# Two of eight pixel half tiles per block summed by ScalarE's accumulator output, and the memsets moved to the front of VectorE's stream

## What was changed

Of the eight half tiles of a block, numbers 2 and 6 are no longer halved by GpSimd and reduced by VectorE. ScalarE reads each of their six channels (128 x 256, float32) with a copy whose accumulator output writes the sum; the copied values go to a tile that nobody reads. The six copies of a half stand in two groups of three, at the ends of two following slots. Semaphores count the halves of the two paths apart. VectorE's memsets stand ahead of the setup instead of in its midst, and GpSimd's loop no longer begins with a wait for them: only its first `u_split` waits. Five offsets shift by one slot, and GpSimd's `hid_low` stands one slot later.

```diff
--- before.py
+++ after.py
@@ -49,12 +49,13 @@
 
 
 
+ACT_HALVES, ACT_SUMS = (2, 6), 3
 HALVE, SUM = -38, -35
 U_SLOT, UT_SLOT, W_SLOT, VAR_SLOT, PN_SLOT, PT_SLOT = -19, -18, -16, -15, -14, -12
 H2_SLOTS, STAT2_SLOT = (26, 28), 32
-XHAT_SLOTS, XT_SLOTS = (31, 32), (37, 39)
-FC1_SLOTS = (42, 43, 45, 49, 50, 52)
-FC2_SLOTS = (46, 48, 54, 56)
+XHAT_SLOTS, XT_SLOTS = (32, 33), (37, 39)
+FC1_SLOTS = (42, 43, 44, 49, 50, 52)
+FC2_SLOTS = (46, 48, 53, 56)
 V_SLOT, AV_SLOT = 5, 8
 G_LEAD = 3
 HEADS_SLOT, A_SLOT, WEIGHTS_SLOT = -30, -23, -14
@@ -102,6 +103,16 @@
 
     found = block_in(s, range(offset, offset + 2 * HPB, 2))
     return None if found is None else found[0] * HPB + found[1]
+
+
+def by_act(n):
+
+    return n % HPB in ACT_HALVES
+
+
+def halves_before(n, act):
+
+    return sum(by_act(k) == act for k in range(n))
 
 
 def image_at(s, offset):
@@ -236,6 +247,7 @@
 
 
         x_ring = sb("x_ring", [128, RING, HCH * PIX], F32)
+        unused = sb("unused", [TP, HCH, PIX], F16)
         pooled = sb("pooled", [TP, 2, NT, NCH], F32)
         u_tok = sb("u_tok", [TP, NT, 4, 16], F16)
         u_stack = sb("u_stack", [128, UBLK * BT], F16)
@@ -314,6 +326,7 @@
         x_in = [sem(f"x_in{i}") for i in range(RING)]
         x_halved = sem("x_halved")
         x_pooled = sem("x_pooled")
+        x_summed = sem("x_summed")
         u_hi_set = sem("u_hi_set")
         u_tok_set = sem("u_tok_set")
         ut_full = sem("ut_full")
@@ -376,7 +389,7 @@
         ATTN = 6
         CONSTS = 5
         WEIGHTS = 9
-        HEADS_DONE, A_DONE = 19, 25
+        HEADS_DONE, A_DONE = 20, 26
 
         block = ctx.enter_context(nc.Block())
 
@@ -385,7 +398,9 @@
         def _(sp):
             def load_x(n):
 
-                wait(sp, x_pooled, n - RING + 1)
+                if n >= RING:
+                    act = by_act(n - RING)
+                    sp.wait_ge(x_summed if act else x_pooled, halves_before(n - RING + 1, act))
                 src = d["x"][(n // 2) * TP:(n // 2 + 1) * TP, (n % 2) * HCH * PIX:(n % 2 + 1) * HCH * PIX]
                 sp.dma_start(x_ring[:, n % RING, :], src).then_inc(x_in[n % RING], 16)
 
@@ -412,7 +427,8 @@
 
             def load_class_weights():
 
-                sp.wait_ge(x_pooled, NHALF)
+                sp.wait_ge(x_pooled, halves_before(NHALF, False))
+                sp.wait_ge(x_summed, halves_before(NHALF, True))
                 for dst, src in ((a_in[:, 0, :], d["a_in_t"][0:EH, :]), (a_in[:, 1, :], d["a_in_t"][EH:EMB, :]),
                                  (a_out_early[:, :, :], d["a_out_t"][0:HID // 2, :].rearrange("(m p) n -> p m n", p=128)),
                                  (a_out_late[:, :, :], d["a_out_t"][HID // 2:HID, :].rearrange("(m p) n -> p m n", p=128)),
@@ -466,7 +482,10 @@
             def u_split(b):
 
                 sums = pooled[:, b % 2, :, :].unsqueeze(2).broadcast_to([TP, NT, 2, NCH])
-                pool.wait_ge(x_pooled, HPB * (b + 1))
+                if b == 0:
+                    pool.wait_ge(memory_set, 2)
+                pool.wait_ge(x_pooled, halves_before(HPB * (b + 1), False))
+                pool.wait_ge(x_summed, halves_before(HPB * (b + 1), True))
                 wait(pool, ut_full, b)
                 p.tensor_copy(u_tok[:, :, 0:4:2, 0:NCH], sums).then_inc(u_hi_set, 1)
                 pool.wait_ge(u_hi_set, b + 1)
@@ -513,9 +532,8 @@
                 p.tensor_tensor(hid[:, b % 2, 1, m, :], gelu32[:, n % GELU_RING, :], hid[:, b % 2, 0, m, :],
                                 ALU.subtract).then_inc(hid_set, 1)
 
-            pool.wait_ge(memory_set, 2)
             for s in range(FIRST_SLOT, LAST_SLOT):
-                chunk = block_in(s - 5, FC1_SLOTS)
+                chunk = block_in(s - 6, FC1_SLOTS)
                 if chunk is not None:
                     hid_low(MT * chunk[0] + chunk[1])
                 if block_at(s, U_SLOT) is not None:
@@ -525,7 +543,7 @@
                 if block_at(s, STAT2_SLOT) is not None:
                     normal_h(block_at(s, STAT2_SLOT))
                 n = half_at(s, HALVE)
-                if n is not None:
+                if n is not None and not by_act(n):
                     halve(n)
 
             pool.wait_ge(cls_v, CLS_SS)
@@ -550,6 +568,20 @@
                 a.activation(gelu32[:, n % GELU_RING, :], src, ACT.Gelu, bias=b1[:, m:m + 1], scale=1.0 / WSCALE)
                 a.activation(hid[:, b % 2, 0, m, :], src, ACT.Gelu, bias=b1[:, m:m + 1],
                              scale=1.0 / WSCALE).then_inc(gelu_set, 1)
+
+            def patch_sums(n, first):
+                b, i = divmod(n, HPB)
+                if first == 0:
+                    act.wait_ge(x_in[n % RING], 16 * (n // RING + 1))
+                    wait(act, pn_set, b - 1)
+                    wait(act, u_tok_set, b - 1)
+                    wait(act, x_summed, halves_before(n, True))
+                for c in range(first, first + ACT_SUMS):
+                    k = (n % 2) * HCH + c
+                    ins = a.activation(unused[:, c, :], x_ring[:, n % RING, c * PIX:(c + 1) * PIX], ACT.Copy,
+                                       accum_out=pooled[:, b % 2, i // 2, k:k + 1])
+                if first + ACT_SUMS == HCH:
+                    ins.then_inc(x_summed, 1)
 
             def copy_y_hi(b):
                 act.wait_ge(y_full, b + 1)
@@ -624,6 +656,10 @@
                 chunk = block_in(s - 1, FC1_SLOTS)
                 if chunk is not None:
                     gelu(MT * chunk[0] + chunk[1])
+                for first in range(0, HCH, ACT_SUMS):
+                    n = half_at(s - first // ACT_SUMS, SUM)
+                    if n is not None and by_act(n):
+                        patch_sums(n, first)
 
 
             act.wait_ge(y_full, NIMG)
@@ -909,31 +945,12 @@
                 dve.wait_ge(setup_v, count[0])
 
             v = nc.vector
-            dve.wait_ge(attn_in, 16 * ATTN)
-            step(v.tensor_reduce(c_sum[:, 0:1], c_raw[:, :], AX.X, ALU.add))
-            step(v.tensor_scalar(c_sum[:, 1:2], c_sum[:, 0:1], -1.0 / EMB, None, ALU.mult))
-            step(v.tensor_scalar(c_cen[:, :], c_raw[:, :], c_sum[:, 1:2], None, ALU.add))
-            dve.wait_ge(setup_p, 1)
-
-            def split_rows(dst, src, tmp):
-
-                step(v.tensor_copy(tmp, src))
-                step(v.tensor_copy(dst[0:32, :], src[0:32, :]))
-                step(v.tensor_tensor(dst[32:64, :], src[32:64, :], tmp[32:64, :], ALU.subtract))
-
-            split_rows(c_stack[:, :], g_ps[0:64, 0:EMB], setup16[:, 0:EMB])
-            step(v.tensor_copy(cct[:, 0, :], s_ps[0][:, 0:64]))
-            step(v.tensor_copy(cct[0:64, 1, :], s_ps[0][0:64, 64:128]))
-            dve.wait_ge(const_in, 16 * CONSTS)
             v.memset(u_tok[:, :, :, :], 0.0)
             v.memset(u_stack[64:128, :], 0.0)
             for stack in (c_stack, gram_stack, a_stack, mv_stack):
                 v.memset(stack[64:128, :], 0.0)
             v.memset(p_stack[64:128, 0, :], 0.0)
             v.memset(p_stack[0:64, 1, :], 0.0)
-
-            v.tensor_copy(mask_k1[:, :].rearrange("p (h t) -> p h t", h=4),
-                          mask_k0[0:K1, 0:K1].unsqueeze(1).broadcast_to([K1, 4, K1]))
             v.memset(p_tok[:, :, :, :], 0.0).then_inc(memory_set, 1)
             dve.wait_ge(memory_set, 1)
             v.memset(p_tok[:, :, 0:8:2, NCH:NCH + 1], 1.0)
@@ -942,6 +959,25 @@
             v.memset(half_c[:, :], 0.5)
             v.memset(minus_half[:, :], -0.5).then_inc(memory_set, 1)
             dve.wait_ge(memory_set, 2)
+
+            dve.wait_ge(attn_in, 16 * ATTN)
+            step(v.tensor_reduce(c_sum[:, 0:1], c_raw[:, :], AX.X, ALU.add))
+            step(v.tensor_scalar(c_sum[:, 1:2], c_sum[:, 0:1], -1.0 / EMB, None, ALU.mult))
+            step(v.tensor_scalar(c_cen[:, :], c_raw[:, :], c_sum[:, 1:2], None, ALU.add))
+            dve.wait_ge(setup_p, 1)
+
+            def split_rows(dst, src, tmp):
+
+                step(v.tensor_copy(tmp, src))
+                step(v.tensor_copy(dst[0:32, :], src[0:32, :]))
+                step(v.tensor_tensor(dst[32:64, :], src[32:64, :], tmp[32:64, :], ALU.subtract))
+
+            split_rows(c_stack[:, :], g_ps[0:64, 0:EMB], setup16[:, 0:EMB])
+            step(v.tensor_copy(cct[:, 0, :], s_ps[0][:, 0:64]))
+            step(v.tensor_copy(cct[0:64, 1, :], s_ps[0][0:64, 64:128]))
+            dve.wait_ge(const_in, 16 * CONSTS)
+            step(v.tensor_copy(mask_k1[:, :].rearrange("p (h t) -> p h t", h=4),
+                               mask_k0[0:K1, 0:K1].unsqueeze(1).broadcast_to([K1, 4, K1])))
 
             def heads_view(ps, c, n):
                 return ps[0:HD, c:c + 64 * n].rearrange("p (h c) -> p h c", h=n)
@@ -1013,7 +1049,7 @@
 
             def patch_sums(n):
                 b, i = divmod(n, HPB)
-                dve.wait_ge(x_halved, n + 1)
+                dve.wait_ge(x_halved, halves_before(n + 1, False))
                 if i == 0:
                     wait(dve, pn_set, b - 1)
```

(14 more changed lines are left out.)

## The computation

```python
pooled = x.reshape(Bb, Cc, n, K, n, K).sum(axis=(3, 5))          # K = 16: 256 pixels to one number
out = jnp.einsum('bcij,ce->bije', pooled, channel_weights)       # 12 channels to 192 columns
...
h = h + attn(layernorm(h))
patch_out = gelu(layernorm(h)[:, 6:] @ fc1_w.T + fc1_b) @ fc2_w.T + fc2_b
```

## Baseline

| | before |
|---|---|
| median of three runs | 1538.01 us (1536.15 to 1539.61) |
| the profiled execution: time, span | 1536.91 us, 1535.1 us |
| TensorE, matmuls, busy | 1379.2 us, 90% |
| VectorE busy | 1354.2 us, 88% |
| GpSimd busy | 1263.9 us, 82% |
| ScalarE busy | 933.5 us, 61% |
| HBM traffic over the span | 220 GB/s |

### One profiled run, no edit

The page is one execution under the profiler, slowest core; times in us unless marked ns, Lnnn a source line. Parts: engine busy times, 40 slices in busy tenths (PEclk is TensorE's granted clock), DMA queues, the critical chain, the costliest instruction groups (busy, mean ns, idle before and its releaser), DMA issues.

```text
span 1535.1 us, 47862 instructions
## 1 busy us (share of the span) xinstructions
PE 1379.2 (90%) x17854; PEld 1050.4 (68%) x17854; DVE 1354.2 (88%) x2849; ACT 933.5 (61%) x1976; POOL 1263.9 (82%) x1230
## 2 busy tenths in 40 slices
PE   7167999899999998999999999999999999999988
PEld 2145677777776777777777777777777767777667
DVE  2889999999999999999999999999999999987242
ACT  0135766667666666766666766667566665676531
POOL 4677998989999998999998999999999998863410
PEclk9988999999999999999999999999999999999999
DMA  7687777777777877777777777787787877760010
GB/s 253 256 289 253 233 252 237 242 243 241 242 263 228 258 235 247 249 247 262 236 241 232 249 251 250 238 262 239 231 260 241 266 234 229 244 177 28 25 49 16
DMA packets 89883, 342.62 MB, mean 223 GB/s; under 512 B 9897, under 2 KB 37559, under 8 KB 89336
## 3 DMA queue, kind: packets, MB, share of 16 engines
q1 hardware_dynamic: 89656, 339.56, 68.4%
HBM read 318.48 MB, written 19.86 MB: 220 GB/s over the span
## 4 chain that ended last, share of the span: by engine, by line
PE 49%; DVE 29%; issue 13%; ACT 6%; DMA 1%; POOL 1%; DVEq 0%; SPq 0%; ACTq 0%; POOLq 0%
PE f_ps L652 24%; PE y_ps L652 10%; DVE st L996 7%; DVE pooled L1022 6%; PE s_ps L652 6%; DVE g_stack L990 5%; PE g_ps L652 3%; DVE st L1002 3%; DVE y_t L1012 2%; PE k_ps L652 2%; DVE bn L1040 2%; ACT gelu L550 1%; PE m_ps L652 1%; ACT p_stack L596 1%; ACT hid L551 1%
## 5 line engine op out<-in xcount | busy, mean ns | idle before, releaser
L463 POOL TENSOR_TENSOR x_ring<-x_ring 128x768 f32<-128x768 f32 x392 | 707.1, 1816 | 33.0 <-DVE minus_half L943 19.2
L996 DVE SCALAR_TENSOR_TENSOR st<-s_ps,mask_k 128x392 f32<-128x392 f32 x768 | 424.3, 553 | 21.7 <-PE s_ps L652 20.8
L513 POOL TENSOR_TENSOR hid<-gelu,hid 128x512 f16<-128x512 f32 x294 | 339.7, 1160 | 51.1 <-ACT hid L551 50.5
L1022 DVE TENSOR_REDUCE pooled<-x_ring 128x6 f32<-128x768 f32 x392 | 367.4, 939 | 6.6 <-POOL x_ring L463 6.5
L542 ACT ACTIVATE g_hi<-g_ps 128x392 f16<-128x392 f32 x384 | 191.2, 498 | 235.9 <-PE g_ps L652 235.0
L652 PE MATMUL f_ps<-w_hi,hid 128*128 128x192 f16 x2352 | 322.7, 246 | 0.0
L652 PE MATMUL f_ps<-w_lo,hid 128*128 128x192 f16 x1176 | 289.3, 246 | 0.0
L652 PE MATMUL s_ps<-g_stack,p_stack 128*128 128x196 f16 x1536 | 255.2, 251 | 15.6 <-DVE st L996 14.8
L990 DVE SCALAR_TENSOR_TENSOR g_stack<-g_hi,neg_lo,g_ps 128x392 f16<-128x392 f16 x384 | 234.2, 610 | 15.9 <-ACT g_hi L542 15.7
L652 PE MATMUL f_ps<-x_hi,w_hi 128*128 128x512 f16 x588 | 224.0, 381 | 2.1 <-ACT hid L551 2.0
L652 PE MATMUL f_ps<-x_hi,w_lo 128*128 128x512 f16 x588 | 223.3, 380 | 0.0
(11 more groups left out here) (171 smaller groups left out, 2053.4 us busy)
## 6 DMA issues: line engine op xcount, KB each, us to landing
x_ring<-in_x SPq DMA_DIRECT2D x392, 768.0 KB, 5.0
out<-o_tok SPq DMA_DIRECT2D x49, 384.0 KB, 5.9
x_ring<-in_a_in_t SPq DMA_DIRECT2D x2, 1440.0 KB, 12.7
cx<-xhat SPq DMA_DIRECT2D x124, 4.5 KB
ch<-h_tok SPq DMA_DIRECT2D x124, 4.5 KB
a_out_early<-in_a_out_t SPq DMA_DIRECT2D x1, 1440.0 KB, 19.0
a_out_late<-in_a_out_t SPq DMA_DIRECT2D x1, 1440.0 KB, 20.6
y_t<-in_gate SPq DMA_DIRECT2D x1, 1152.0 KB, 6.1
```

The costliest lines, as they stand in the source:

```text
L463: p.tensor_tensor(w[:, :, 0:PIX // 2], w[:, :, 0:PIX // 2], w[:, :, PIX // 2:PIX], ALU.add).then_inc(x_halved, 1)
L513: p.tensor_tensor(hid[:, b % 2, 1, m, :], gelu32[:, n % GELU_RING, :], hid[:, b % 2, 0, m, :], ALU.subtract).then_inc(hid_set, 1)
L996: v.scalar_tensor_tensor(st0[:, s % S0_RING, :], s_ps[s % 2][:, 0:2 * TOK], 0.0, mask_k0[:, :], ALU.max, ALU.mult).then_inc(relu0_set, 1)
L1022: v.tensor_reduce(pooled[:, b % 2, i // 2, c:c + HCH], w[:, :, 0:PIX // 2], AX.X, ALU.add).then_inc(x_pooled, 1)
```

## Measured

The edit saved 1.4% of the run time.

The kernel after takes 1515.79 us (median of four runs, 1513.93 to 1516.46) against 1538.58 us for the kernel before, run beside it: a ratio of 0.9855, with a 95% interval of 0.9839 to 0.9870. The forecast was 1493 us. The change gained 22.8 us, half of what was forecast.

A forecast was written before the change was run, and what follows sets the result against it. VectorE was taken as the nearest limit at 27.6 us a block; about 1 us less a block over some 45 blocks, 45 us, gave 1493 us, 8 times in 10 between 1440 and 1550.

The forecast's parts named there:

- VectorE is the nearest limit: Steady stage: VectorE busy 96%, ahead of TensorE 94%, GpSimd 93% and ScalarE 67%, at 27.6 us a block.
- About 1 us a block: Steady stage: expected gain out of VectorE's 1.9 us, to 26.6 us a block, 45 us over some 45 blocks.
- The room behind VectorE: Steady stage: TensorE could do a block in about 24.3 us, from 583 matmuls in 40 us after the pooling.
- A relief of 1.9 us: Steady stage: two sums of 0.94 us off each block, VectorE's work falling from 26.5 to 24.6 us.
- GpSimd as an engine with room: Steady stage: two halvings of 1.82 us off each block, GpSimd's work falling from 25.6 to 22 us.
- too dear in the sum: ScalarE's twelve new sums: 0.5 to 0.65 us each, 6 to 7.8 us a block, estimated from the normalisation.
- strongest way to the other side: Steady stage: ScalarE's backlog holds g back, TensorE waits; 28 us a block, about 1557 us; slower by over 0.2%: 0.28.
- The start: Before the steady stage: memsets moved ahead of the setup chain shift the start by at most 2 us either way.

## Review

### Why the prediction was right in its direction and wrong in its size

**The main cause.** The kernel is faster because VectorE no longer makes two of the eight sums of a block (512 tokens). With those two sums left out of the kernel before, and nothing else changed, it took 1517.2 us; the whole change takes 1515.8 us, from 1538.6 us. Of the rest, two parts nearly cancel: GpSimd's relief of two halvings is worth some 13 us, and only once VectorE is relieved, and ScalarE's new work takes about 11 us back.

**VectorE is the nearest limit: right.** With GpSimd relieved alone, of two halvings a block, the kernel took 1538.5 us, the same as before. With VectorE relieved alone of two sums it gained 22 us.

**"About 1 us a block" of VectorE's 1.9 us: wrong, and this is the step that failed.** In the steady stage a block gained 0.38 us (27.62 to 27.24). The forecast let ScalarE's new work take some 0.9 of the 1.9 us and nothing else stand in the way. Measured, ten of ScalarE's twelve sums took 0.30 us; with them left out VectorE's relief still brought only 0.68 us, so 1.2 of the 1.9 us were missing with ScalarE nearly unloaded. Two things were wrong in it:

- The room behind VectorE was taken as 27.6 down to 24.3 us, from the rate of matmuls in a stretch of the tail. With all of VectorE's sums left out, ten of ScalarE's twelve and two of GpSimd's eight halvings, the block went to 25.97 us, at 1448.2 us for the kernel, and TensorE's work made up 80% of the chain of waits. So the room for all eight sums together is 1.65 us a block, and not 3.3. That the tail holds other matmuls explains little of it: 41% of them are of the cheap product of the attention with v, against 35% in the steady stage, which by the steady stage's busy time for each kind is worth about 0.4 us a block, an estimate. Why the steady stage does not reach the rest of the tail's rate stays open.
- A relief of 1.9 us was set against the mean of a block. But VectorE holds up some of the block's 15.7 slots and TensorE others, and the loop over `g_ps` keeps either from running far ahead. After the change the four slots around the removed sums went 1.66 us shorter, nearly all of the relief; the slots behind them, in most of which TensorE has pieces of the feed-forward products, were 1.21 us longer. With the two sums left out alone, the four slots were 1.09 us shorter and four of those behind them 0.66 us longer. In the trace VectorE's idle time grew with it: from 400 to 1300 us it was idle 34 us before and is 75 us after (900 less 865.6 and 825.1 us busy). That the longer slots are TensorE's was read from the trace's order of time and the offsets, and not tested slot by slot.

**GpSimd as an engine with room: not said, and it mattered.** The prediction gave GpSimd 25.6 us of work a block before and saw no limit in it. With all eight sums taken from VectorE alone, and GpSimd's work as before, its queue held the block at 26.7 us, 95% busy. It stood only 0.9 us behind VectorE, so a change that relieved VectorE alone would have run into it soon. That the change relieves both is worth some 13 us: 1517.2 us with VectorE's relief alone, 1504.5 us with GpSimd's as well, ScalarE summing only one channel in six, and the memsets and offsets of the change, which were worth nothing and nothing to 4 us.

**ScalarE: too dear in the sum, right as a danger.** A sum was estimated at 0.5 to 0.65 us, and the twelve at 6 to 7.8 us a block. A sum takes 0.40 us in a batch, and ScalarE's busy time grew by 4.5 us a block. The estimate came from the normalisation, whose instruction took 539 ns for 192 elements, with bias and scale from tensors, where the copy of 256 elements takes 409 ns without. The Trainium skill, "ScalarE: Activation LUTs", section "What ACT_TABLE_LOAD costs", says that an ACTIVATE with immediate scale and bias takes 186 ns + 0.833 ns an element, and about 93 ns more for each operand read through a pointer. The trace agrees: 409 ns for 256 elements with immediates, where the page gives an estimate of 399, and 539 ns for 192 elements with two pointers, where it gives 532. The prediction's strongest way to the other side was a ScalarE backlog that holds g back. It is there: with ScalarE cut to one channel in six the kernel took 1504.5 us, 11 us less, and VectorE's idle time ahead of the split of g fell from 25.5 to 12.6 us in 900. ScalarE's sums took nearly half of the gain that the block would have had, 0.30 of 0.68 us, and not all of it. The rise of that idle time with the change, from 9.1 to 25.5 us, is no measure of the backlog, though: it was 22.6 us with VectorE's two sums left out alone, where ScalarE has no more to do than before. With the sums spread one to a slot the kernel took 1512.5 us, so most of this cost is the load itself and not the bunching.

**The start: right.** The forecast allowed the moved memsets 2 us either way; alone they gave 1538.9 us against 1538.7 us.

### What to carry to other kernels

Before pricing a relief, find the floor that stands behind the engine: leave out all of that engine's work of the kind, and look at which queue the chain of waits then names. Here the first floor was GpSimd at 26.7 us a block, and with GpSimd relieved as well the next was TensorE at 26.0 us, both far above the 19 us of work (26.5 less eight times 0.94) that VectorE's own rows would leave it. Where two in-order engines alternate as the limit from slot to slot, work taken out of one slot shortened that slot here, and later slots gave part of it back; price it by the slots that the engine holds and not by its share of the block. Two reliefs in series are not a sum: the second (GpSimd's here) was worth nothing alone and some 13 us after the first. And a wait that grows when the waiting engine is relieved need not be the fault of the engine it names: take work from that one, and look at the time.

### What the runs showed of the hardware

ScalarE's accumulator output is a second instruction, ACTIVATION_READ_ACCUMULATOR, of 195 ns; with a copy of 409 ns before it, a new pair begins every 0.40 us in a batch, since each instruction begins before the one ahead of it has ended.

Relieving GpSimd did not make VectorE's own instructions shorter: with 727 us of GpSimd's work in 900 in the place of 836, the sums still took 939 ns and the ReLU 552 ns each. Nor does it show within one run, the one with two halvings left out: sums with GpSimd busy from their start to their end took 939 ns (153 of them), and those with it busy for less than a fifth of that time 937 ns (32). The Trainium skill, "GPSIMD Engine Reference", section "1. Specifications", lists their SBUF interfaces as shared, with contention for VectorE instructions with two SBUF inputs or in a 2-port mode; the sums read one tensor, from SBUF, and the ReLU one from PSUM and one from SBUF, and the rows show no contention for either.

TensorE showed as busy 94% before, and still had the room from 27.6 to 26.0 us a block; in the run that reached 26.0 us it showed as busy 98% (881.79 of 900 us). The Trainium skill, "Perfetto Trace Analysis", section "Identifying the Most-Contended Engine", says that the busy share of matmuls is not a good measure of how close TensorE is to its limit. In this kernel it did better than the matmul rate of the tail: 94% of 27.62 us is 25.9 us, and the floor measured was 25.97 us, where the rate had given 24.3 us.
